# Products with zeros on TensorE at three places of a four-part image kernel

**Profile.** The page is one execution under the profiler, slowest core; times in us unless marked ns, Lnnn a source line. Parts: engine busy times, 40 slices in busy tenths (PEclk is TensorE's granted clock), DMA queues, the critical chain, the costliest instruction groups (busy, mean ns, idle before and its releaser), DMA issues. The chain is left out here.

```text
span 13116.4 us, 89637 instructions
## 1 busy us (share of the span) xinstructions
PE 9388.6 (72%) x27880; PEld 2809.0 (21%) x27880; DVE 8526.8 (65%) x7942; ACT 4359.3 (33%) x5374; POOL 7715.3 (59%) x3710
## 2 busy tenths in 40 slices
PE   7677767767666777767767667777767767667777
PEld 1112122121211212122121211212122121211212
DVE  2376666667666676766667666676766667666676
ACT  1233333423333233333423333233333423333233
POOL 0373756737566473755737566473756737566473
PEclk9576767767677777767767677776767767677676
DMA  0342432424234241432424234241432424234241
GB/s 13 91 115 57 120 102 70 117 67 111 78 97 125 50 115 57 120 99 71 119 65 109 79 96 125 50 115 56 120 102 70 117 66 112 79 96 125 50 120 53
DMA packets 358663, 1181.05 MB, mean 90 GB/s; under 512 B 67483, under 2 KB 68747, under 8 KB 358023
## 3 DMA queue, kind: packets, MB, share of 16 engines
q1 hardware_dynamic: 331703, 1157.28, 34.7%
q10 hardware_dynamic: 24800, 15.62, 0.6%
q0 software_dynamic: 1520, 0.78, 0.0%
HBM read 1004.06 MB, written 156.02 MB: 88 GB/s over the span
## 5 line engine op out<-in xcount | busy, mean ns | idle before, releaser
L1227 POOL TENSOR_TENSOR arena<-arena 128x1024 f32<-128x1024 f32 x1536 | 3661.6, 2399 | 1802.9 <-PE ps L1009 1055.5
L1182 DVE TENSOR_TENSOR_SCAN arena<-ps,arena 128x1024 f32<-128x1024 f32 x1152 | 2630.7, 2284 | 859.1 <-ACT ps L1120 823.1
L1243 POOL TENSOR_TENSOR arena<-arena 128x1024 f32<-128x1024 f32 x1152 | 2717.5, 2359 | 695.5 <-DVE arena L1182 695.0
L1120 ACT ACTIVATE ps<-arena,v_na 128x1024 f32<-128x1024 f32 x1536 | 1716.8, 1118 | 3252.0 <-DVE arena L1182 1991.3
L1009 PE MATMUL ps<-arena,sel_y 128*32 128x512 f32 x6144 | 1999.7, 788 | 280.4 <-POOL arena L1243 280.4
L915 DVE TENSOR_REDUCE arena<-ps 128x1 bf16<-128x512 f32 x1632 | 1123.3, 688 | 1382.1 <-PE ps L698 1379.2
L698 PE MATMUL ps<-arena 32*128 32x512 bf16 x1632 | 775.7, 475 | 940.3 <-DVE arena L915 930.8
L723 PE MATMUL ps<-arena 33*128 33x512 f32 x3264 | 1125.3, 772 | 275.8 <-ACT arena L867 228.4
L867 ACT ACTIVATE arena<-ps 128x512 f32<-128x512 f32 x1632 | 879.3, 590 | 1077.7 <-PE ps L723 1077.7
L735 PE MATMUL ps<-arena 128*64 128x512 f32 x3264 | 1102.8, 760 | 3.5 <-ACT arena L867 3.5
L1172 DVE TENSOR_TENSOR_SCAN ps<-ps,arena 128x1024 f32<-128x1024 f32 x384 | 877.8, 2286 | 207.4 <-ACT ps L1120 189.7
(11 more groups left out here) (214 smaller groups left out, 11858.0 us busy)
## 6 DMA issues: line engine op xcount, KB each, us to landing
arena<-scan_dtu SPq DMA_DIRECT2D x770, 512.0 KB, 6.0
arena<-scan_dt SPq DMA_DIRECT2D x770, 512.0 KB, 4.7
arena<-scan_bc SPq DMA_DIRECT2D x260, 512.0 KB, 7.2
scan_dt<-arena SPq DMA_DIRECT2D x68, 512.0 KB, 7.9
scan_dtu<-arena SPq DMA_DIRECT2D x68, 512.0 KB, 4.8
scan_dt<-arena SPq DMA_DIRECT2D x68, 256.0 KB, 4.1
scan_dtu<-arena SPq DMA_DIRECT2D x68, 256.0 KB, 4.8
XN<-arena SPq DMA_DIRECT2D x204, 64.0 KB, 4.1
```

Source lines behind the costliest of these rows:

```text
L1120: nc.scalar.activation(ps[2][:], dtr[:, i // 2 % DTR, :], ACT.Exp, scale=v_na[:, at:at + 1]).then_inc(m_da, 1)
L1182: nc.vector.tensor_tensor_scan(step[:, i % NBUF, o], ps[2][:, o], step[:, i % NBUF, o], 0.0, ALU.mult, ALU.add).then_inc(m_h, 1)
L1227: pool.tensor_tensor(step[:, i % NBUF, :], dur[:, i // 2 % DUR, :], Bb[2 * (k // 2) + f], ALU.mult).then_inc(m_bu, 1)
L1243: pool.tensor_tensor(step[:, i % NBUF, :], step[:, i % NBUF, :], Cb[2 * (k // 2) + f], ALU.mult).then_inc(m_hcp, 1)
```

**Starting point.**

- median of 3 runs: 13124.92 us (13098.46 to 13136.03)
- profiled execution: its time, its span: 13118.14 us, 13116.4 us
- PE busy: 9388.6 us (72%)
- DVE busy: 8526.8 us (65%)
- POOL busy: 7715.3 us (59%)
- ACT busy: 4359.3 us (33%)
- mean granted TensorE clock: 0.729 of 2.4 GHz
- mean's products, L1030, all 256 records: 1055 / 1126 / 1222 ns (min, median, max)
- input projections, w_x, L1432, all 512 records: 1055 / 1087 / 1224 ns
- products 128x512 bf16, L1491, 384 records: mean 414 ns
- conv taps 128x512 f32, L1270, 576 records: 590 / 592 / 1223 ns

**Task.**

```python
x = x + attention(_gn(x))            # 6 heads, softmax over 1024 pixels
x = x + selective_scan(_gn(x))       # 4 directions, 16 states, then mean/var over channels, gelu
x = x + top30_mask(_gn(x))           # depthwise 3x3 conv, keep x at the 30 highest scores
x = x + mix(_gn(x))                  # "L3": chunked scan with gates

# the two spots that matter here
yc = (yc - mean_over_channels(yc)) * rsqrt(var_over_channels(yc) + 1e-5) * ln_weight + ln_bias
zxbcdt = useq @ in_proj_w.T          # mix: 192 -> z (384), x/B/C (448), dt (12)
```

**Patch.** Three runs of products with a 128 x 32 tile of zeros are put into TensorE's stream: 14 ahead of the scan's last sums, 5 between those sums and the mean, and 16 between the second group norm and the mix. Each has 512 bf16 columns and writes 32 partitions of a PSUM bank that is free there. The wait `m_cl >= 6` moves ahead of the last sums, since it is what makes that bank free.

```diff
+        c_zero = sb("c_zero", [128, 32], BF16)
...
+                nc.vector.memset(c_zero[:], 0.0).then_inc(s_w, 1)
...
+        def keep_clock(n, at):
+            for _ in range(n):
+                nc.tensor.matmul(at[0:32, :], c_zero[:], c_identb[:].unsqueeze(1).to_broadcast([128, HALF // 128, 128]),
+                                 start=True, stop=True)
+
         def scan_pe(pe, front):
...
+
+            pe.wait_ge(m_cl, 6)
+            keep_clock(14, bank(3))
             for h in range(2):
                 sums(NSTEP // BATCH - 1, h)
-
-            pe.wait_ge(m_cl, 6)
+            keep_clock(5, bank(3))
             for src, ready, each, done, P in ((YA, m_ev, 0, m_mu, ps[0]), (SQR, m_sq, 2, m_va, ps[1])):
...
                     norm_pe(pe, 3)
+                    keep_clock(16, bank(6))
                     mix_pe(pe)
```

**Outcome.** Faster: a run takes 1.5% less time than it did.

| | before | changed |
|---|---|---|
| median, 8 runs each | 13120.8 us (13098.46 to 13136.03) | 12914.98 us (12902.9 to 12931.76) |
| ratio | | 0.9845, 95% interval 0.9834 to 0.9855 |
| span of the profiled execution | 13116.4 us | 12912.6 us |
| mean granted clock | 0.729 | 0.744 |

The kernel is 206 us faster, 12.9 us for each of the 16 images.

A forecast was written before the change was run, and what follows sets the result against it. The prediction took TensorE at half its clock as the limit where the change acts; 14 us an image in the mix plus 1 us at the mean, 15 us x 16 images = 240 us, gave 12,885 us, range 12,770 to 13,115.

The forecast's parts named there:

- TensorE is the limit at the start of the mix: Start of the mix: TensorE fully busy at clock 0.50, first projections 23.68 us, dt products 8.55, VectorE idle 11.55 for them.
- its nine taps would become the next limit: Mix: VectorE's first nine taps become its next limit, its idle 11.55 us nearly vanishes, its start moves 4 us forward.
- products in pairs of 128 and 64 rows don't lift the clock but keep it once lifted: Projections: such pairs don't lift the clock (early w_q 1.01 us a record) but keep it once lifted (later 0.54 us).
- 16 products of 32 columns lift it and fit in the 7.25 us for which TensorE waits: Ahead of the mix's projections: 16 zero products lift the clock, take about 6.8 us at most, and cost nothing.
- The way to the other side: Strongest counter-case: 32-column products don't lift the clock and outlast their gap by 1 us at two places an image: 13,157 us.
- The dt products: Mix, after the first projections: shrink from 8.55 towards 4.3 us; with only 12 columns they may let the clock fall again.
- The last two projections: Mix, after the dt products: a clock falling again there would take some of what these projections could add.
- The mean: Mean's products, 16.07 us at half clock: clock mostly still falls, so 1 us an image of a possible 8 us.
- The sum: Whole kernel: 14 us an image in the mix and 1 us at the mean, 15 us x 16 images = 240 us.

**Why the prediction was right.**

The change takes 12,915 us instead of 13,121, where 12,885 was forecast with a range of 12,770 to 13,115. The mechanism was the forecast one, and the sizes were close. The cause is TensorE's clock at the start of the mix. With the zero products ahead of them the first three input projections ran at a granted clock of 1.00 and took 12.51 us; before, at 0.50, they took 23.68. With the same 16 products cut to 12 rows, the clock stayed at 0.50, the projections took 23.68 us and the dt products ended 114.6 us after the start of the products for the mean over channels, as before, instead of 101.1. That is 13.5 us an image. Runs of one and the same kernel differed by some 280 us, and traces of the long ones had that much more waiting in a small VectorE operation of the attention, a maximum of two columns. With that operation given one input in both kernels, the change was worth 214.1 us (12866.42 against 12652.36 us), 13.4 us an image; their traces differ by 13.8 us an image up to the dt products.

Point by point:

- That TensorE is the limit at the start of the mix was right. VectorE's idle time for the dt products fell from 11.5 to 1.8 us on average, and its first tap started 5.5 instead of 9.3 us after the first projection. That its nine taps would become the next limit was not reached: it still waited for TensorE. Later work only moved along: the mix's last output product came 13.6 us earlier.
- That products in pairs of 128 and 64 rows don't lift the clock but keep it once lifted was right: from the first projection to the end of the dt products TensorE was busy for 31.68 of 32 us at 0.50 with the 12-row zero products ahead, and with the full-height ones the first 12 us were at 1.00. The Trainium skill, "TensorE: Matmul & The Clock Gate", section "What's actually happening", says that activity releases the throttle. By that rule these projections would have lifted the clock themselves; the traces disagree, and decide.
- That 16 products of 32 columns lift it and fit in the 7.25 us for which TensorE waits was right: they took 5.1 to 6.5 us and left 0.8 to 2.2 us idle. (The 6.8 us forecast at most are more than 16 x 0.41 = 6.6 us, and 12.6 us for the projections less than the 24 x 0.54 = 13.0 us that its own row gives; 12.51 came.) The way to the other side, that they wouldn't lift it, did not come. The run with 12 rows shows that busy time by itself would not have been enough; the prediction named no row from which these products would lift the clock, so that step was assumed and is in part luck.
- The dt products were mis-sized. About 4.3 us were counted, 6.2 were measured on average (5.8 to 6.7), since the clock fell 1.6 to 3.8 us before their end. VectorE's dt chain therefore started 13.5 us earlier instead of the 15 us worked out, of which 14 were counted. The last two projections got nothing, 8.08 us each, as had been allowed for. What they would give with the clock held through the dt products was not tried.
- The mean was put at 1 us an image and gave nothing: the pause ahead of it, 4.8 to 6.4 us before, was 5.2 us, and the clock fell 4.0 to 5.3 us after the last zero product, at the latest 0.05 us behind the start of the mean's products. With only the 14 and 5 products around the scan's last sums these took 16.09 us. With 27 products instead of 5 the pause was 0.49 us and they took 8.50 us.
- The sum was therefore 15 us x 16 = 240 us against 206 us measured, 12.9 us an image. Of the 2.1 us an image too much, 0.5 are VectorE's start in the mix and 1.0 is the mean. The rest lies outside both: from the mix's last output product to the next image's mean it was 786.1 - 258.3 = 527.8 us before and 773.9 - 244.7 = 529.2 us with the change, while the stretch ahead of the first image's mean became 6.1 us shorter. In the pair with the one-input maximum the stretch between images took 512.8 and 512.6 us, so the loss doesn't repeat; its cause was not followed up.

**What to carry to other kernels.**

Look at the granted clock of each stretch, not at how busy TensorE is: here TensorE was busy without a pause at 1.2 GHz for 32.2 us, at whose end VectorE was waiting, and 5 to 6.5 us of full-height products in the pause just ahead brought its first three projections from 23.68 to 12.51 us, without delaying them, since the pause had room. The filler has to reach close to the work: the one that ended 5.2 us early gave nothing, the one that ended 0.5 us early gave 7.6 us. And before crediting a stretch with what its products gained, look at what the next step will meet sooner; here 5 of 7.6 us at the mean were lost where VectorE came to work beside GpSimd, and only 1.1 were left at the end of the mix.

**What was not expected of the hardware.**

- TensorE's being busy was not enough to lift the clock. Products with 12 rows, back to back for 7.00 us, left it at 0.50, and so did six pairs of products with 128 and with 64 rows in 23.68 us. The same 16 products with 128 rows (and zeros for weights) lifted it 3.0 to 5.9 us after their start, and the float32 convolution taps with 128 rows in the kernel before 3.3 to 4.6 us after theirs.
- A VectorE operation on two inputs of 16 bf16 numbers took from 0.18 to 9.14 us, each of the 229 long ones ending with a GpSimd product, some only after a whole run of them. The same kernel ran at one of two levels, about 12,840 and 13,125 us, and traces at the higher one had 364 us of this operation, traces at the lower one 78 to 122 us. With one input it took 0.186 us in all 51 cases, and none of 14 runs was at the higher level; on that chip only one of 14 unedited runs was, so that count proves little. The median with one input, 12,866 us, is 27 us above the lower level; why isn't known.
- Comparing kernels with such a wait in them can mislead by more than the change: the kernel whose 16 zero products had 12 rows took 12,882 us beside a kernel before at about 12,840 and 13,125 us, though its mix had the same durations. Only the stretches of the trace showed that. At the lower level it is still 0.34% longer than the kernel before (95% interval 0.14 to 0.53%), as is the one with only the 19 products (0.33%); why isn't known either.
